# Recurrent block and pair-routed experts on one core: roots by Newton rounds, a new order of the first quad, ReLU ahead of the x_T copy

**Trace summary.** The page is one execution under the profiler, slowest core; times in us unless marked ns, Lnnn a source line. Parts: engine busy times, 40 slices in busy tenths (PEclk is TensorE's granted clock), DMA queues, the critical chain, the costliest instruction groups (busy, mean ns, idle before and its releaser), DMA issues.

```text
span 440.4 us, 9471 instructions
## 1 busy us (share of the span) xinstructions
PE 368.1 (84%) x2620; PEld 333.4 (76%) x2620; DVE 285.3 (65%) x1009; ACT 232.0 (53%) x683; POOL 315.4 (72%) x406
## 2 busy tenths in 40 slices
PE   0664878997998999899779999999999999999910
PEld 0563757885887788788569999999999999999900
DVE  5768599877877667465315666658766666677630
ACT  1532843755655255232226767667667676676600
POOL 3969575897798877877773577588677676676780
PEclk9998698998999999999969999999999999999975
DMA  7889999901211233253484244446545444333000
GB/s 208 230 239 350 332 355 339 328 14 73 110 38 39 109 147 128 111 175 147 151 247 102 64 128 128 126 118 173 142 125 140 122 116 126 96 98 82 3 1 0
DMA packets 59019, 63.38 MB, mean 144 GB/s; under 512 B 7698, under 2 KB 53998, under 8 KB 58967
## 3 DMA queue, kind: packets, MB, share of 16 engines
q1 hardware_dynamic: 50088, 44.76, 36.0%
q0 software_dynamic: 7392, 17.80, 11.2%
q10 hardware_dynamic: 1488, 0.22, 0.3%
HBM read 26.79 MB, written 37.71 MB: 146 GB/s over the span
## 4 chain that ended last, share of the span: by engine, by line
PE 43%; POOL 21%; issue 13%; DVE 8%; ACT 7%; DMA 3%; ACTq 2%; SPq 0%; POOLq 0%; DVEq 0%
PE state L1267 12%; POOL slots L401 10%; PE hid L1255 10%; PE ffn L1267 9%; ACT hid_T L670 6%; POOL slots L409 3%; POOL rz L376 2%; PE inp L1096 2%; DMA lam_raw<-n_L_attn_log_lambda_dram 1%; PE inp L1245 1%; PE turn L1245 1%; PE ffn L1160 1%; PE ffn L1123 1%; POOL rows L350 1%; DVE gate L861 1%
## 5 line engine op out<-in xcount | busy, mean ns | idle before, releaser
L478 POOL DMA_INDIRECT out_dram<-rows x91 | 92.5, 1016 | 45.3 <-DVE rows L1044 25.2
L1255 PE MATMUL hid<-x_T,W_pair 128*128 128x128 f32 x728 | 96.0, 275 | 0.0
L1255 PEld LDWEIGHTS hid<-x_T,W_pair 128*128 128x128 f32 x728 | 88.5, 192 | 0.0
L654 ACT ACTIVATE W_pair<-W_all 128x256 f32 x182 | 65.9, 420 | 0.0
L401 POOL DMA_INDIRECT slots<-rows,place_i x52 | 53.4, 1027 | 15.5 <-issue 15.5
L1267 PE MATMUL state<-W_all,hid_T 128*128 x368 | 53.1, 287 | 6.8 <-ACT hid_T L670 6.8
L670 ACT ACTIVATE hid_T<-hid 128x512 f32<-128x512 f32 x91 | 54.1, 595 | 5.9 <-PE hid L1255 5.9
L1267 PEld LDWEIGHTS state<-W_all,hid_T 128*128 128x128 f32 x368 | 44.5, 191 | 15.1 <-issue 15.0
L474 POOL TENSOR_TENSOR rows<-rows 128x128 f32<-128x128 f32 x91 | 43.3, 477 | 15.6 <-ACT rows L674 13.4
L563 ACT ACTIVATE gate<-hid 128x512 f32<-128x512 f32 (+1 forms) x48 | 28.1, 593 | 44.6 <-PE hid L1074 44.5
L1160 PE MATMUL ffn<-w2T,gate 128*128 128x128 f32 x372 | 48.1, 281 | 0.0
(11 more groups left out here) (199 smaller groups left out, 756.4 us busy)
## 6 DMA issues: line engine op xcount, KB each, us to landing
slots<-pad_row SPq DMA_DIRECT2D x7, 2535.0 KB, 24.3
rows<-slots SPq DMA_DIRECT2D x91, 130.0 KB, 2.2
rows<-slots SPq DMA_DIRECT2D x91, 65.0 KB, 2.3
rows<-in_L_attn_x_dram SPq DMA_DIRECT2D x16, 256.0 KB, 10.8
out_dram<-rows POOLq DMA_INDIRECT x91, 2.3
W_all<-in_L_ffn_W_dram SPq DMA_DIRECT2D x2, 512.0 KB, 7.7
W_row<-in_L_ffn_W_dram SPq DMA_DIRECT2D x2, 512.0 KB, 11.1
slots<-rows,place_i POOLq DMA_INDIRECT x64, 3.7
```

The source lines that it names most:

```text
L478: nc.gpsimd.indirect_dma_start(out_rows, bass.IndirectOffsetOnAxis(ap=row_of(t)[:, TOKEN:TOKEN + 1].bitcast(U32), axis=0), out_of(t), None ...
L654: made = nc.scalar.activation(W1_pair[t % W1_RING][:, k], W1_all[:, bass.ds(of[k], 1), :].rearrange("p o h -> p (o h)"), ACT.Copy)
L1255: made = pe.matmul(wide[t % 4][:, c * P:(c + 1) * P], W[:, c * P:(c + 1) * P], x_T[:, t % 4, :], start=True, stop=True)
```

**Starting point.**

- median of 3 runs: 442.44 us (442.30 to 443.69)
- the profiled execution: 442.14 us, span 440.4 us
- TensorE busy: 368.1 us (84%)
- GpSimd busy: 315.4 us (72%)
- VectorE busy: 285.3 us (65%)
- ScalarE busy: 232.0 us (53%)
- granted clock of TensorE, mean: 0.953

**Reference program.**

```python
xn = _layernorm(x)                                  # over 128 features
# branch s
u   = rmsnorm(xn) * ssm_w
Bu  = einsum('btd,nd->btn', u, B_w)                 # 32 states
h_t = sigmoid(log_lambda) * h_(t-1) + Bu_t          # scan over 512 tokens
x1  = xn + einsum('btn,dn->btd', hs, C_w) + D_skip * u
z   = rmsnorm(x1) * ffn_w
s   = x1 + (silu(z @ w1.T) * (z @ w3.T)) @ w2.T     # 344 hidden
# branch g: 8 experts, two for each token
p   = softmax(xn @ Wg); pick top 2, weights scaled to sum 1
y_e = relu(xn @ W1[e] + b1[e]) @ W2[e] + b2[e]      # 256 hidden
g   = silu(sum over the two experts of weight_e * y_e)
out = x + s * g
```

**Modification.** Four things. The roots that give the norm factors of quads 0 and 1, and the late RMS factors of groups 8 to 15, are made on VectorE by a first guess from the bits and three Newton rounds, with no power on GpSimd; quads 2 and 3 keep the powers. The order of the first quad's work is laid anew on ScalarE, VectorE and GpSimd. The statistics of groups 12 to 15 and the norm block of quad 3 go to the end of iteration 1 on VectorE (and GpSimd's part to iteration 2). In the loop over slot tiles the ReLU goes ahead of the x_T copy. The diff, cut to its core:

```diff
 STEPS = 13
+ROOT_ROUNDS = 3
+ROOT_STEPS = 1 + 3 * ROOT_ROUNDS
+ROOT_GUESS = 1597463007.0
 LATE = 3
...
         gap_square, var = sb("gap_square", [P, QT]), sb("var", [P, QT])
+        variances, roots = sb("variances", [P, 2, TILES]), sb("roots", [P, 2, TILES])
+        var_rms, var_eps = variances[:, 0], variances[:, 1]
+        a_all, rstd = roots[:, 0], roots[:, 1]
+        newton = sb("newton", [P, 2 * QT])
         t1, t2 = sb("t1", [P, QT]), sb("t2", [P, QT])
...
-            def a_pow(k):
+            def norm_powers(k):
                 of = tiles_of(k)
...
                 nc.gpsimd.tensor_tensor(a_all[:, of], var_rms[:, of], minus_half[:], ALU.pow).then_inc(a_done, 1)
-                pool.wait_ge(a_done, k + 1)
-                nc.gpsimd.tensor_tensor(shift[:, of], minus_mean[:, of], a_all[:, of], ALU.mult).then_inc(shift_done, 1)
-
-            def rstd_pow(k):
-                of = tiles_of(k)
-                pool.wait_ge(var_done, k + 1)
+                pool.wait_ge(a_done, k - 1)
+                nc.gpsimd.tensor_tensor(shift[:, of], minus_mean[:, of], a_all[:, of], ALU.mult).then_inc(late_shift_done, 1)
                 nc.gpsimd.tensor_tensor(rstd[:, of], var_eps[:, of], minus_half[:], ALU.pow).then_inc(rstd_done, 1)
...
                 of = tiles_of(k)
-                pool.wait_ge(rstd_done, k + 1)
+                if k < 2:
+                    pool.wait_ge(roots_step, ROOT_STEPS * (k + 1))
+                else:
+                    norm_powers(k)
+                    pool.wait_ge(rstd_done, k - 1)
                 nc.gpsimd.tensor_tensor(t1[:], var_eps[:, of], rstd[:, of], ALU.mult)
...
 
-            def z_scale_factor(first, groups, done):
-                of = slice(first * TT, (first + groups) * TT)
-                pool.wait_ge(squared, first + groups)
+            def z_scale_factor(g):
+                of = slice(g * TT, (g + 1) * TT)
+                pool.wait_ge(pool_step, 2)
+                pool.wait_ge(squared, g + 1)
                 nc.gpsimd.tensor_scalar(msq[:, of], square_of[:, of], 1.0 / D, RMS_EPS, ALU.mult, ALU.add).then_inc(msq_done, 1)
-                pool.wait_ge(msq_done, done + 1)
-                nc.gpsimd.tensor_tensor(rz[:, of], msq[:, of], minus_half[:, 0:groups * TT], ALU.pow).then_inc(rz_done, 1)
+                pool.wait_ge(msq_done, g + 1)
+                nc.gpsimd.tensor_tensor(rz[:, of], msq[:, of], minus_half[:, 0:TT], ALU.pow).then_inc(rz_done, 1)
 
...
 
-            a_pow(0)
-            rstd_pow(0)
             norm_scales(0)
...
                 v_tiles(g)
-            a_pow(1)
-            rstd_pow(1)
             norm_scales(1)
+            for g in range(2):
+                z_scale_factor(g)
+                z_scale(g)
             row_ends(0)
-            for g in range(2):
-                z_scale_factor(g, 1, g)
-                z_scale(g)
             for i in range(B):
...
                 if i + 2 < POOL_ZS:
-                    z_scale_factor(i + 2, 1, i + 2)
+                    z_scale_factor(i + 2)
                     z_scale(i + 2)
...
                         v_tiles(g)
-                if i == 0:
-                    a_pow(2)
-                    rstd_pow(2)
-                    norm_scales(2)
-                if i == 1:
-                    a_pow(3)
-                    rstd_pow(3)
-                    norm_scales(3)
-                if i == 6:
-                    z_scale_factor(8, 4, POOL_ZS)
-                if i == 9:
-                    z_scale_factor(12, 4, POOL_ZS + 1)
+                if i == 0 or i == 2:
+                    norm_scales(i // 2 + 2)
                 if odd:
...
             def u_tiles(g):
-                act.wait_ge(shift_done, g // 4 + 1)
+                if g < 8:
+                    act.wait_ge(shift_done, g // 4 + 1)
+                else:
+                    act.wait_ge(late_shift_done, g // 4 - 1)
                 for j in range(TT // 2 if g < 4 else TT):
...
 
+            def ffn_high(i):
+                nc.scalar.activation(w13T_hi[i][:], hid[2 + i][:, 0:FF], ACT.Copy, scale=ffn_col[:, 0:1]).then_inc(ffn_hi, 1)
+
+            u_tiles(0)
             act.wait_ge(small_loaded, 16 * 8)
             act.wait_ge(ffn_w_t, 1)
-            for i in range(2):
-                nc.scalar.activation(w13T_hi[i][:], hid[2 + i][:, 0:FF], ACT.Copy, scale=ffn_col[:, 0:1]).then_inc(ffn_hi, 1)
+            ffn_high(0)
+            u_T_copy(0)
+            u_tiles(1)
+            u_T_copy(1)
+            in_copy(0)
+            u_tiles(2)
             act.wait_ge(dve_consts, 1)
...
             made.then_inc(C_hi_done, 1)
-            nc.scalar.activation(lam_tanh[:], lam_raw[:], ACT.Tanh, scale=0.5).then_inc(lam_tanh_done, 1)
-            u_tiles(0)
-            u_tiles(1)
-            u_T_copy(0)
-            u_tiles(2)
-            u_T_copy(1)
-            in_copy(0)
-            u_tiles(3)
             u_T_copy(2)
             in_copy(1)
+            u_tiles(3)
+            ffn_high(1)
             u_T_copy(3)
             in_copy(2)
+            nc.scalar.activation(lam_tanh[:], lam_raw[:], ACT.Tanh, scale=0.5).then_inc(lam_tanh_done, 1)
             in_copy(3)
...
                         of[t + 2 + i] = numbers[2 * i:2 * i + 2]
-                if t % 2 == 0 and 0 <= t // 2 + 1 and t + 2 < SLOT_TILES:
-                    x_T_copy(t // 2 + 1)
                 if 0 <= t < SLOT_TILES:
                     relu(t)
+                if t % 2 == 0 and t + 2 < SLOT_TILES:
+                    x_T_copy(t // 2 + 1)
                 if t + 2 < SLOT_TILES:
...
 
+            def reciprocal_roots(at, of, work, step, before):
+                nc.vector.tensor_scalar(at.bitcast(I32), of.bitcast(I32), -0.5, ROOT_GUESS, ALU.mult, ALU.add).then_inc(step, 1)
+                for r in range(ROOT_ROUNDS):
+                    done = before + 1 + 3 * r
+                    dve.wait_ge(step, done)
+                    nc.vector.tensor_tensor(work, at, of, ALU.mult).then_inc(step, 1)
+                    dve.wait_ge(step, done + 1)
+                    nc.vector.scalar_tensor_tensor(work, work, -0.5, at, ALU.mult, ALU.mult).then_inc(step, 1)
+                    dve.wait_ge(step, done + 2)
+                    nc.vector.scalar_tensor_tensor(at, work, 1.5, at, ALU.add, ALU.mult).then_inc(step, 1)
+
+            def norm_roots(k):
+                of = tiles_of(k)
+                dve.wait_ge(var_done, k + 1)
+                reciprocal_roots(roots[:, :, of], variances[:, :, of], newton[:].rearrange("p (i t) -> p i t", i=2),
+                                 roots_step, ROOT_STEPS * k)
+                dve.wait_ge(roots_step, ROOT_STEPS * (k + 1))
+                nc.vector.tensor_tensor(shift[:, of], minus_mean[:, of], a_all[:, of], ALU.mult).then_inc(shift_done, 1)
+
+            def late_z_factors(first, k):
+                of = slice(first * TT, first * TT + QT)
+                dve.wait_ge(squared, first + 4)
+                nc.vector.tensor_scalar(msq[:, of], square_of[:, of], 1.0 / D, RMS_EPS, ALU.mult, ALU.add).then_inc(late_step, 1)
+                dve.wait_ge(late_step, (ROOT_STEPS + 1) * k + 1)
+                reciprocal_roots(rz[:, of], msq[:, of], newton[:, 0:QT], late_step, (ROOT_STEPS + 1) * k + 1)
+
             def u_tiles(g):
...
                 of = slice(g * TT, (g + 1) * TT)
-                dve.wait_ge(rz_done, POOL_ZS + (1 if g < 12 else 2))
+                dve.wait_ge(late_step, (ROOT_STEPS + 1) * (1 if g < 12 else 2))
                 dve.wait_ge(z_t, g - 1)
...
             norm_factors(0)
+            norm_roots(0)
             dve.wait_ge(in_loaded, 16 * 3)
...
             nc.vector.tensor_copy(tile_no[:], tile_no_i[:]).then_inc(tables_made, 2)
-            for i in range(2):
+            def ffn_low(i):
                 dve.wait_ge(ffn_hi, i + 1)
...
                                                ALU.mult, ALU.subtract).then_inc(ffn_lo, 1)
+
+            u_tiles(0)
+            u_tiles(1)
             dve.wait_ge(small_loaded, 16 * 8)
             nc.vector.tensor_tensor(Dw_row[:], D_row, ssm_row, ALU.mult).then_inc(Dw_made, 1)
+            u_tiles(2)
+            u_tiles(3)
+            ffn_low(0)
+            for g in range(4, 8):
+                stats(g)
+            route(0)
             dve.wait_ge(C_hi_done, 1)
...
             made.then_inc(C_lo_done, 1)
+            route(1)
+            ffn_low(1)
             dve.wait_ge(lam_tanh_done, 1)
             nc.vector.tensor_scalar(lam[:], lam_tanh[:], 0.5, 0.5, ALU.mult, ALU.add).then_inc(lam_done, 1)
-            for g in range(4):
-                u_tiles(g)
-            for g in range(4, 8):
-                stats(g)
-            route(0)
-            route(1)
+            norm_factors(1)
+            norm_roots(1)
             scan(0)
-            norm_factors(1)
             hs_low(0)
...
             stats(9)
+            z_low(0)
             stats(10)
             stats(11)
+            z_low(1)
             norm_factors(2)
```

(24 more changed lines are left out.)

**Forecast.** The prediction took TensorE to bound the slot-tile loop, the kernel's second half. Its terms, -18 + 1 - 1.2 - 1 + 1, came to about -18 us, giving 424.0 us, range 419.5 to 430.

**Outcome.** Run time went down by 3.7%.

| | before | after |
|---|---|---|
| median | 442.37 us (441.83 to 443.69) | 426.19 us (425.96 to 426.84) |
| ratio | | 0.9632, interval 0.9609 to 0.9656 |
| span of the profiled execution | 440.4 us | 424.2 us |
| even tile's second product of the first pair starts | 230.72 us | 231.64 us |
| even tile's second product of the last pair starts | 418.54 us | 402.40 us |

The kernel is 16.2 us faster. The table splits that: 0.9 us lost ahead of the slot-tile loop, 17.1 us won in it (187.8 to 170.8 us), nothing behind it.

What follows compares the result with a forecast made beforehand.

Steps and rivals of the forecast that it cites:

- The loop, forecast 18.5 us, cut to 18: Slot-tile loop: ReLU ahead of the x_T copy saves TensorE 0.42 us in each of 44 pairs, 18.5 us, of which 18 kept.
- GpSimd as the nearest rival in the loop: Slot-tile loop: GpSimd needs about 3.5 us per pair against TensorE's 3.8 us; no separate chance given.
- The first quad: first hidden product, the first of the gated feed-forward, 1 us later: Ahead of the loop: transposes start some 2.5 us earlier, but ScalarE's order and two norm blocks delay this product about 1 us.
- The norm block out of VectorE's chain ahead of the second scan: 1 us: Ahead of the loop: a norm block leaves VectorE's chain before the second scan, a gain of 1 us.
- statistics put into iteration 1 may cost 1 us: Ahead of the loop: statistics put into iteration 1 may cost 1 us.
- The late powers: 1.2 us forecast: Ahead of the loop: late powers off GpSimd free a 3.64 us wait at 184.19 us; TensorE felt about 1.2 us.
- the net forecast for all ahead of the loop, about nothing: All terms ahead of the loop: +1, -1.2, -1 and +1 us, leaving the total at about -18 us.

**Why the forecast of 424.0 us for 426.19 us came out nearly right.**

**The main cause, said outright.** ScalarE's ReLU ahead of the x_T copy in the slot-tile loop takes a TensorE wait out of each pair of tiles: 4.21 us become 3.79 us, and the loop 187.8 us becomes 170.8 us. With that swap alone the kernel before went from 442.8 to 424.5 us; with that swap alone undone the changed kernel took 445.4 us.

**The loop, forecast 18.5 us, cut to 18.** Right in mechanism and per pair: 0.42 us forecast, 0.42 measured. The loop gave 17.1 us. The pair of 4.98 us accounts for 1.2 us of the difference: where the stores go over from four tiles behind to one, GpSimd issues two stores per product three times, and at 3.79 us per pair there was no longer room to hide that. It is the same pair in every kernel with the ReLU first, and in none with the copy first. Its cause was read from the timeline, not tried in a run.

**GpSimd as the nearest rival in the loop.** It was put at about 3.5 us per pair, against 3.8 us of TensorE, and didn't take over: weight loads fill 99% of TensorE's time in the loop.

**The first quad: first hidden product, the first of the gated feed-forward, 1 us later.** Right. The first transposes started 2.0 us earlier (15.30 us), but by the fourth group they were 2.4 us late. By the timeline that is because ScalarE makes a group's tiles only behind the copies of the group before: the fourth group's from 24.70 us, right behind the copies of 24.45 and 24.63 us. The second z transposes, right ahead of the first hidden product, came at 46.74 us instead of 45.85 us.

**The norm block out of VectorE's chain ahead of the second scan: 1 us.** Right: the state output behind it starts at 73.59 us, before at 74.38 us, and TensorE's wait ahead of it fell from 1.03 to 0.25 us.

**The failed step: "statistics put into iteration 1 may cost 1 us".** The change moved the statistics and the norm block of the last quad of sequences, quad 3, to the end of iteration 1 of the feed-forward on VectorE, and GpSimd's factors of that quad to iteration 2. TensorE lost 9 to 10 us ahead of the loop, and GpSimd's last scatter came 8.2 us later than with quad 3 in its old place. Three things happened. First, the statistics and the norm block (3.2 + 1.1 us on VectorE) stand straight ahead of a gate product and a sum, and TensorE's next transposes start 0.1 us after that sum ends (91.18 and 91.08 us). Second, GpSimd's factors of quad 3 had moved out of this iteration too, so that its wide products of the next quad came forward into VectorE's chain of small operations on pages. In the changed kernel, VectorE and GpSimd:

```profile
80.84 1.05 POOL L357 TENSOR_TENSOR rows<-Dw_row,q 128x512 f32<-128x512 f32 x1
...
81.00 0.93 DVE L817 TENSOR_SCALAR count_i<-total_i 128x28 int32<-128x28 int32 x1
...
81.97 1.32 POOL L360 TENSOR_TENSOR rows<-rows 128x512 f32<-128x512 f32 x1
82.17 1.16 DVE L821 TENSOR_TENSOR page_counts<-pages_now 128x28 f32<-128x28 f32 x1
...
83.25 1.04 POOL L357 TENSOR_TENSOR rows<-Dw_row,q 128x512 f32<-128x512 f32 x1
83.37 0.99 DVE L824 TENSOR_TENSOR_SCAN page_ends<-ones,page_counts 128x29 f32<-128x29 f32 x1
84.37 1.27 POOL L360 TENSOR_TENSOR rows<-rows 128x512 f32<-128x512 f32 x1
84.40 1.28 DVE L827 TENSOR_TENSOR jump<-page_ends,last_end 128x28 f32<-128x28 f32 x1
85.60 3.17 DVE L711 BATCH_NORM_STATS2 bn<-rows 128x6 f32<-128x128 f32 x16
```

Each slow operation of VectorE ends within 0.1 us of the end of a GpSimd product: 81.93 and 81.89, 83.33 and 83.29, 84.36 and 84.29, 85.68 and 85.64. The same three last operations in the kernel before, beside a GpSimd power:

```profile
80.30 2.90 POOL L326 TENSOR_TENSOR a_all<-var_rms,minus_half 128x16 f32<-128x16 f32 x1
...
82.22 0.19 DVE L795 TENSOR_TENSOR page_counts<-pages_now 128x28 f32<-128x28 f32 x1
...
82.44 0.22 DVE L798 TENSOR_TENSOR_SCAN page_ends<-ones,page_counts 128x29 f32<-128x29 f32 x1
...
82.69 0.19 DVE L801 TENSOR_TENSOR jump<-page_ends,last_end 128x28 f32<-128x28 f32 x1
```

took 0.19 to 0.22 us. The chain took 4.9 us instead of 1.3 us. Third, GpSimd then waited 12.7 us for squares that come behind TensorE's next work, and the two powers of quad 3, 2.9 us each, fell behind that wait, with scatters behind them:

```profile
98.29 0.20 POOL L382 TENSOR_SCALAR msq<-square_of 128x4 f32<-128x4 f32 x1 [12.66 <-ACT squares L546]
...
105.38 2.94 POOL L333 TENSOR_TENSOR roots<-variances,minus_half 128x16 f32<-128x16 f32 x1
```

Near 141 us TensorE waited 5.8 us for a z from GpSimd, and the scatters ended late. With the statistics alone put back the wait at 91 us fell by 4.2 us and the time by 1.8 us to 424.4 us. With GpSimd's part back too, the same three small operations took 0.19 to 0.22 us again, both waits were gone, and the time was 419.0 us.

**The late powers: 1.2 us forecast.** The forecast took the late RMS factors' two powers off GpSimd for the sake of TensorE's own wait at 185 us, which was 1.16 us and went away. But that wait alone had slack behind it: TensorE then stood still for slot rows (5.7 us, and then a lower clock). The forecast stopped ahead of this. GpSimd's scatters ran almost without a break until 218 us, and the slot rows they write are what TensorE waited for. Each power off GpSimd brings them forward by 2.9 us (the last one starts at 211.11 us without the two powers and at 216.91 us with them, on one chip). In the changed kernel nothing of this was left to see. Of the two ways into the loop, the feed-forward came 9 us later than before, and the slot rows came later too, by 2.8 us, as moving quad 3 held up GpSimd by more than the powers had freed. With quad 3 in its old place, the late roots on VectorE were worth 6.8 us by the spans (423.1 to 416.3 us), and 8.9 us by the medians (427.3 to 418.4 us).

So the net forecast for all ahead of the loop, about nothing, was near the measured loss of 1.7 to 2.6 us (426.2 us against 424.5 us with the ReLU alone first, 445.4 against 442.8 us without it), but as a sum of terms much larger than those named: about 5.5 us of gain (424.5 to 419.0 us, with quad 3 left in its place) and 7.2 us of cost (419.0 to 426.2 us, by moving quad 3). That these two nearly cancel is luck; the forecast had sized neither.

**What to carry to other kernels.**

When an in-order engine serves a pipelined loop, let it first do the operation whose input is oldest; an operation that must wait for a newer input holds back all behind it. Where two parts of a program meet, look for every chain that ends there: taking work off one of them (GpSimd's powers ahead of the scatters) pays only if the same change makes neither that chain nor the other (TensorE's feed-forward) late in another place. Before moving work into an iteration, look at which of its operations stand ahead of something that the busiest engine waits for, and at what the work that it displaces will then run beside.

**What the runs showed of the hardware.**

Small VectorE operations (28 columns) took 0.93 to 1.28 us instead of 0.18 to 0.22 us while a 512-column product with two SBUF inputs ran on GpSimd, and ended with it. The Trainium skill, "SBUF — State Buffer", section "Who interferes with whom", says that VectorE and GpSimd share one port pair under an exclusive lock, and that a VectorE instruction with two SBUF inputs contends with a GpSimd instruction that reads SBUF. The trace agrees for the wide products; the first of the four slowed operations (0.93 us) is a shift with one input, for which the same section names the 2-port modes of such operations as another way into the lock, then held for the whole instruction; no run here shows in which mode it ran. For the power the trace differs: VectorE's operations with two SBUF inputs took 0.19 us in the middle of a GpSimd power of 2.90 us that reads SBUF as well, so that power did not keep them out for its whole length.

A GpSimd power costs by columns: 2.90 to 2.94 us for 16 columns, 1.01 to 1.05 us for 4 (changed kernel).

After standing still for 4.84 us and 0.87 us near 222 us, TensorE had a mean granted clock of 0.72 from 220 to 232 us, between the levels of 1.2 and 2.4 GHz; from 224.3 to 226.9 us it was 0.50, the level of 1.2 GHz, and the twelve products there (start 224.33 us) took 2.77 us. The same twelve took 1.60 us in the changed kernel, which had no such wait and a clock of 1.00 there.
